# Four fused transformer layers with a mixture of experts: a new written order of the experts, and new weights for ordering the steps of the two attention halves

**Profiler page.** How to read it: one execution, slowest core, us unless ns; L and a number is a source line. 1 busy time by engine, 2 the same in 40 slices (tenths; PEclk the granted TensorE clock), 3 DMA queues, 4 the chain that set the end, 5 groups by cost and what they waited for, 6 DMA issues and landing times. The chain is left out here.

```text
span 3550.4 us, 61837 instructions
## 1 busy us (share of the span) xinstructions
PE 3175.3 (89%) x24016; PEld 2475.3 (70%) x24016; DVE 1568.4 (44%) x4051; ACT 1547.1 (44%) x3403; POOL 874.2 (25%) x991
## 2 busy tenths in 40 slices
PE   6999998889989999875898898869999999998996
PEld 4778776676777767654777787746677767776765
DVE  4544465435555564442100000065455656555533
ACT  3554555535545455341121121135555555554553
POOL 2121233222322233221000000052233434332322
PEclk8999999999999999876999999979999999999998
DMA  8543454444453554723556545364334645355422
GB/s 175 66 57 56 59 87 69 62 61 70 67 78 62 61 80 68 166 40 130 188 191 194 170 166 175 115 101 55 44 58 65 82 59 78 57 75 67 61 44 38
DMA packets 394607, 319.34 MB, mean 90 GB/s; under 512 B 151711, under 2 KB 378271, under 8 KB 394303
## 3 DMA queue, kind: packets, MB, share of 16 engines
q1 hardware_dynamic: 374550, 280.97, 44.4%
q0 software_dynamic: 8272, 23.73, 2.5%
q10 hardware_dynamic: 11493, 10.70, 0.9%
HBM read 134.33 MB, written 37.22 MB: 48 GB/s over the span
## 5 line engine op out<-in xcount | busy, mean ns | idle before, releaser
L1045 DVE TENSOR_REDUCE a_maxima<-a_bank 128x2 f32<-128x512 f32 (+3 forms) x576 | 344.9, 647 | 228.2 <-PE a_bank L668 219.4
L896 ACT ACTIVATE a_prob<-a_bank 128x512 f32<-128x512 f32 (+1 forms) x640 | 338.3, 601 | 176.6 <-PE a_bank L688 171.0
L932 ACT ACTIVATE b_group_hidden<-b_bank,b_b 128x256 f32<-128x256 f32 x312 | 131.0, 471 | 508.2 <-PE b_bank L754 508.2
L896 ACT ACTIVATE c_prob<-c_bank 128x512 f32<-128x512 f32 (+1 forms) x512 | 272.3, 597 | 164.0 <-PE c_bank L688 161.2
L1045 DVE TENSOR_REDUCE c_maxima<-c_bank 128x2 f32<-128x512 f32 (+2 forms) x448 | 263.8, 638 | 128.5 <-PE c_bank L668 127.8
L799 PE MATMUL a_bank<-a_causal_b,keep_identb 128*128 128x256 bf16 (+1 forms) x768 | 253.4, 330 | 63.3 <-DMA a_qs<-a_parts_q 29.5
L754 PE MATMUL b_bank<-b_group_xt,b_w 128*128 128x256 f32 x1248 | 297.8, 400 | 0.8 <-DVE b_group_xt L1086 0.8
L754 PEld LDWEIGHTS b_bank<-b_group_xt,b_w 128*128 128x128 f32 x1248 | 249.0, 202 | 37.9 <-DVE b_group_xt L1086 1.2
L738 PE MATMUL b_bank<-b_w,b_group_hidden 128*128 128x256 f32 x1248 | 273.9, 380 | 0.0
L738 PEld LDWEIGHTS b_bank<-b_w,b_group_hidden 128*128 128x128 f32 x1248 | 238.0, 191 | 32.5
L1086 DVE COPY b_group_xt<-b_bank 128x512 f32<-128x512 f32 x39 | 27.0, 692 | 340.7 <-PE b_bank L754 312.3
(11 more groups left out here) (237 smaller groups left out, 6684.3 us busy)
## 6 DMA issues: line engine op xcount, KB each, us to landing
b_w<-in_L_xattn_e_w SPq DMA_DIRECT2D x78, 1024.0 KB, 8.0
a_qs<-a_parts_q SPq DMA_DIRECT2D x384, 128.0 KB
c_qs<-c_parts_q SPq DMA_DIRECT2D x288, 128.0 KB
a_ks<-a_parts_k SPq DMA_DIRECT2D x192, 128.0 KB
c_ks<-c_parts_k SPq DMA_DIRECT2D x96, 128.0 KB
b_group_x<-sorted_in SPq DMA_DIRECT2D x39, 256.0 KB, 7.2
sorted_out<-b_group_y ACTq DMA_DIRECT2D x39, 256.0 KB, 5.5
sorted_in<-a_zeros SPq DMA_DIRECT2D x8, 1024.0 KB
```

Source lines behind the costliest of these rows:

```text
L896: act.activation(prob[0:rows, first:first + cols], bank[0:rows, 0, 0:cols], ACT.Exp, scale=SCALE).then_inc(k.own(s), 1)
L932: ins = act.activation(hidden[:, f, :], bank[:, 0, j * S:(j + 1) * S], ACT.Gelu, bias=b1[:, f:f + 1])
L1045: v.tensor_reduce(maxima[:, q:q + qn, h:h + n].rearrange("p q h -> p h q"), bank[:, 0, 0:cols].rearrange("p (j q n) -> p j q n", j=n, q=qn ...
```

**Old kernel.**

| | before |
|---|---|
| median of three runs | 3531.7 us (3526.52 to 3534.48) |
| the profiled execution | 3552.23 us, span 3550.4 us |
| PE busy | 3175.3 us (89%) |
| DVE / ACT / POOL busy | 1568.4 / 1547.1 / 874.2 us |
| granted TensorE clock, mean | 0.943 |
| PE busy from 1650 to 2200 us (phase b) | 489.49 of 550 us, clock 0.96 |
| PE busy from 0 to 89 us | 56.05 us, clock 0.85, DMA share 0.87 |
| PE busy from 1000 to 1500 us (phase a) | 454.63 of 500 us, clock 0.96 |
| PE busy from 2400 to 2800 us (phase c) | 383.35 of 400 us, clock 0.98 |

**Task.**

```python
B, S, D, C, H, FF, E, K = 16, 256, 256, 77, 16, 1024, 8, 2
def layer0(x, ctx):                       # norm first
    x = x + mha(ln(x), ln(x), causal=True)
    x = x + mha(ln(x), ctx)
    return x + relu(ln(x) @ w1 + b1) @ w2 + b2
def layer1(x, ctx):                       # norm last, 8 experts, 2 a token
    x = ln(x + mha(x, x, causal=True))
    x = ln(x + mha(x, ctx))
    p = softmax(x @ router_w + router_b)
    topw, topi = top_k(p, 2); topw = softmax(topw)
    h = gelu(einsum("td,edf->etf", x, e_w1) + e_b1)
    eo = einsum("etf,efd->etd", h, e_w2) + e_b2
    return ln(x + combine(eo, topw, topi))
def layer2(x, ctx, mask):                 # norm last, a padding mask
    x = ln(x + mha(x, x, mask)); x = ln(x + mha(x, ctx))
    return ln(x + relu(x @ w1 + b1) @ w2 + b2)
def layer3(x, ctx):
    return ln(x + mha(x, ctx) @ Wo)
```

**Change tried.** In phase b, steps get `behind` entries that fix TensorE's order: the turn of group g stands behind the second quarter of the first matmuls of group g-1; the second quarter of group g stands behind the second matmuls of group g-1; and these stand behind the first quarter of group g. In phases a and c the plan takes every DMA landing as 1.35 times as late, a number by kind of step is added to the urgency, and phase c divides the path by 28 in place of 20. The loads of three sets of weights in phase a go to ScalarE's queue, behind exponentials of the first sequence, in place of SyncE's queue behind the entry of sequences 3 and 5. The arithmetic is the same.

```diff
-    def run(self, phase, per_sequence):
+    def run(self, phase, per_sequence, ahead=None, landing=1.0):
...
-            urgency[k] = s.us + s.lag + max([urgency[n] for n in needs[k]], default=0.0)
+            urgency[k] = s.us + s.lag * (landing if s.landing else 1.0) + max([urgency[n] for n in needs[k]], default=0.0)
         if per_sequence is not None:
-            urgency = {k: way / per_sequence - self.steps[k].b for k, way in urgency.items()}
+            urgency = {k: way / per_sequence - self.steps[k].b + (ahead or {}).get(self.steps[k].kind, 0.0)
+                       for k, way in urgency.items()}
...
-            over[k], land[k] = end, end + s.lag
+            over[k], land[k] = end, end + s.lag * (landing if s.landing else 1.0)
...
-LOADS = {"first": ("sync", 0), "ones": ("scalar", None), "masks": ("scalar", None), 0: ("sync", 0), "bias": ("scalar", None),
-         1: ("sync", 1), "rows": ("sync", 2), "l0_ff": ("sync", 3), 2: ("sync", 5), 3: ("sync", 5)}
+LOADS = {"first": ("sync", ("enter", 0, "a")), "ones": ("scalar", None), "masks": ("scalar", None), 0: ("sync", ("enter", 0, "a")),
+         "bias": ("scalar", None), 1: ("sync", ("enter", 1, "a")), "rows": ("sync", ("enter", 2, "a")),
+         "l0_ff": ("scalar", ("exp", 0, 0, (0, 0))), 2: ("scalar", ("exp", 0, 1, (0, 0))), 3: ("scalar", ("exp", 0, 1, (1, 0)))}
...
+STAGES = {"enters": ("enter", "ctx_load"), "turns": ("turn", "turned"), "projs": ("proj", "high", "rest", "middle", "low", "copy"),
+          "values": ("value_proj", "value"), "shifts": ("shift_high", "shift_rest", "shift_middle", "shift_low", "turn_shift",
+                                                        "turned_shift", "shift_in"),
+          "scores": ("km", "exp"), "pvs": ("pv",), "ends": ("raw", "turn_raw", "recip", "weigh", "turn_normed", "heads"),
+          "outs": ("out", "add"), "ffs": ("ff", "relu"), "gains": ("bias", "gain", "shift")}
+AHEAD = {"a": {"enters": -2.0, "turns": -0.6, "projs": 0.8, "values": -0.4, "scores": 0.1, "pvs": -0.5, "ends": 0.3, "outs": -0.9,
+               "ffs": 3.1},
+         "c": {"enters": 1.9, "projs": 0.2, "shifts": 0.7, "scores": 1.1, "pvs": -0.1, "ends": 0.1, "ffs": -0.7, "gains": -4.3}}
...
-    plan.step("tensor", "group_turn", g, "b", us=0.44, after=[("group_load", g, "b")], takes=["bank"], gives=["x"], x=x, bank=bank)
+    plan.step("tensor", "group_turn", g, "b", us=0.44, after=[("group_load", g, "b")],
+              behind=[("expert", g - 1, "b", 1)] if g else [], takes=["bank"], gives=["x"], x=x, bank=bank)
...
         plan.step("tensor", "expert", g, "b", f, us=1.73,
                   after=[("group_turned", g, "b"), ("w1_load", g, "b")] + ([("expert", g, "b", f - 1)] if f else []),
+                  behind=[("expert_out", g - 1, "b")] if g and f == 1 else [],
...
     plan.step("tensor", "expert_out", g, "b", us=7.0, after=[("gelu", g, "b", FT // 2 - 1), ("w2_load", g, "b")],
+              behind=[("expert", g + 1, "b", 0)] if g + 1 < GROUPS else [],
...
-        plan.run("a", 20.0)
+        plan.run("a", 20.0, ahead_of("a"), 1.35)
...
-        plan.run("c", 20.0)
+        plan.run("c", 28.0, ahead_of("c"), 1.35)
```

More of the change, by code:

```diff
@@ L402 @@
 PHASE_OF = {0: "a", 1: "a", 2: "a", 3: "a", 4: "c", 5: "c", 6: "c"}
-LOADS = {"first": ("sync", 0), "ones": ("scalar", None), "masks": ("scalar", None), 0: ("sync", 0), "bias": ("scalar", None),
-         1: ("sync", 1), "rows": ("sync", 2), "l0_ff": ("sync", 3), 2: ("sync", 5), 3: ("sync", 5)}
+LOADS = {"first": ("sync", ("enter", 0, "a")), "ones": ("scalar", None), "masks": ("scalar", None), 0: ("sync", ("enter", 0, "a")),
+         "bias": ("scalar", None), 1: ("sync", ("enter", 1, "a")), "rows": ("sync", ("enter", 2, "a")),
+         "l0_ff": ("scalar", ("exp", 0, 0, (0, 0))), 2: ("scalar", ("exp", 0, 1, (0, 0))), 3: ("scalar", ("exp", 0, 1, (1, 0)))}
 def start_steps(plan, loads):
     plan.pool("weights", len(LOADS))
-    for name, (queue, entered) in LOADS.items():
+    for name, (queue, step) in LOADS.items():
         plan.step(queue, "load", -1, "a", name, us=0.47 * len(loads["a", name]), lag=4.0, takes=["w"], landing="w",
                   w=("weights", name), transfers=len(loads["a", name]),
-                  behind=[("enter", entered, "a")] if entered is not None else [])
+                  behind=[step] if step else [])
     plan.step("vector", "fill", -1, "a", us=0.5)
@@ L419, in start_steps, with ahead_of @@
     plan.step("vector", "fold", -1, "a", us=0.4, after=[("load", -1, "a", "rows")])
+STAGES = {"enters": ("enter", "ctx_load"), "turns": ("turn", "turned"), "projs": ("proj", "high", "rest", "middle", "low", "copy"),
[6 more added lines that the diff above has]
+         "c": {"enters": 1.9, "projs": 0.2, "shifts": 0.7, "scores": 1.1, "pvs": -0.1, "ends": 0.1, "ffs": -0.7, "gains": -4.3}}
+def ahead_of(phase):
+    return {kind: by for stage, by in AHEAD[phase].items() for kind in STAGES[stage]}
 def weights_in(plan, at):
```

**Predicted.** TensorE was taken to bound all three phases, busy for 3175.3 of 3550.4 us. From 3531.7 us, 55 for phase b and 30 for phase a were taken off, giving 3447 us, range 3395 to 3495.

**Outcome.** The kernel now needs 3.9% less time.

The kernel takes 3390.82 us (median of four runs, 3384.22 to 3396.63) against 3529.11 us before: a ratio of 0.9609 with a 95% interval of 0.9582 to 0.9636, 138 us less.

The account below looks back on a forecast made before the run.

Parts of the forecast that it names:

- that term: Phase b: turning group g inside group g-1 removes waits for rows, about 3.1 us per pair of groups; counted 55 us.
- new waits: Phase b: the feeding queue can make a few, so 55 us is counted where the pairs of groups give 59 us.
- the first that stays: Start of phase b: the wait for rows of 18.3 us, on the way from phase a, was expected to remain.
- one of the two places from which a gain can come: Whole kernel: the change can only win from the 375 us in which TensorE waits and from time at a low clock.
- a third of its waits for queries and context: Phase a: of about 100 us of waits for copied and shifted queries and for the context, 30 us counted as gain.
- Nothing was counted: Phase c: waits called small and scattered, so no gain was put into the sum.
- The forecast's reason: Phase a: a plan expecting later landings puts other work ahead of the waits, and three large loads leave the crowded start.
- The named way to a slower kernel: Phases a and c: sequences collide, drain late, return 25 and 45 us, about 3547 us with phase b's gain; slower: 0.04.

**Why the prediction had the direction and the mechanism of phase b, and missed the size.**

**The main cause, phase b.** Of the 138 us that the change saved, 86 come from phase b, the groups of expert rows. The forecast was that the rows of a group, issued behind a weight load that waits for a buffer, come too late for a turn that the old plan placed right after the second matmuls, and that turning each group inside the one before takes these waits away. That is what happened. With the order of the experts alone the kernel went from 3528.26 to 3442.31 us. With the old order kept on every compute engine and only the rows issued earlier, ahead of the second bias and the second weights, it went to 3453.13 us. The late rows are the cause; two ways to be rid of them give 86 and 75 us. One detail was read too coarsely: the load at which the queue waited was that of the second bias, just ahead of the second weights, 197.9 us in 36 places.

**Where it failed: the size of that term.** It was put at 55 us: 3.1 us of idle time for each of 19 pairs of groups, 59 us, less 4 us for new waits. The new waits did not come, and the idle time was read about rightly: over five profiles with the old order the waits for rows, but for the first that stays, came to 57 to 66 us. The step left out was the clock. The forecast named the time at a low clock as one of the two places from which a gain can come, and then gave it no term. After many of the gaps TensorE went on at 1.2 GHz for a while. Thirty-two matmuls then took 8.76 us in place of 7.07 us, and the same 2656 matmuls of phase b were busy for 584 to 588 us with the gaps and for 559 to 561 us without them, in either order. So the gaps cost some 27 us more than they lasted. Waits and slow matmuls together make phase b 83 to 93 us shorter from profile to profile (644 to 654 against 561 us), and 86 us were timed. By the Trainium skill, "TensorE: Matmul & The Clock Gate", section "HAM oscillation — how this bites in real kernels", a kernel that alternates between short stretches of matmuls and waits for DMA of about 3 to 5 us starts each stretch at the lower clock. The trace agrees in part: the clock was 0.74 in the slice of such a wait and 0.96 over the phase, against 0.99 once the waits were gone, but only after 10 of the 17 gaps ahead of a pair of groups were the matmuls slow, and the gaps here lasted 2.17 to 4.04 us.

**Phase a.** It was put at 30 us, a third of its waits for queries and context. Its old order took 1609 to 1624 us in three profiles, the new one 1576 us, and what the timed 138 us leave for it, after 86 in phase b and some 20 in phase c, is some 30 us. In the same profiles TensorE's waits of all kinds in phase a fell from between 171 and 175 us to 147 us. The size was about right, the way to it was not. The three longest waits for queries fell from 84.1 to 56.5 us, but they fell to 55.8 us as well with the numbers by kind of step alone, where phase a took 1603 us and the kernel gained nothing: these waits don't measure the gain, and that a third of them came out right is luck. Moving three large loads away from the crowded start, later and to ScalarE's queue, brought 4 us alone (3527.81 against 3532.02 us), a ratio of 0.9987 with an interval that reaches past one. By the Trainium skill, "DMA: Bandwidth & Descriptors", section "Issuing engines are not separate DMA queues", another issuing engine saves only the time of issuing; the run with the loads alone agrees in its total, and can't tell the other queue from the later time.

**Phase c.** Nothing was counted, since its waits were small and scattered. Its old order took 1237 to 1247 us in four profiles, its new one 1219 and 1221 us in two, so some 20 us, and TensorE's waits there went from 108 to 87 us. This is the second step that failed: small waits add up, and another order of the same work collected some of them.

**Why phases a and c gained at all.** The forecast's reason was that a plan which expects later landings puts other work ahead of the waits. Alone, that brings no time: with DMA landings planned 1.35 times as late and nothing else, the three waits for queries in phase a fell from 84.1 to 64.0 us and phase a took 1600 us, but phase c took 1263 us and the kernel 3535.62 us against 3528.26 us. With the numbers by kind of step and the 28 of phase c alone it took 3537.63 us, with 1603 us in phase a and 1267 us in phase c. Both phases c are longer than any with the old order. Together the two took 49 us off (3483.15 against 3532.02 us). With 1.30 in place of 1.35 in the finished kernel it took 3424.68 us, and 34 of the 52 us that phases a and c had brought were gone. So no run shows that the numbers describe something of the chip that the old plan had missed; they pick one order out of many that lie some tens of microseconds apart. Why this order is better than its neighbours was not shown, and how good it is among them stays open, since only one neighbour was run, and the 28 of phase c was not tried by itself.

**The other side.** The named way to a slower kernel was that the new orders of phases a and c make sequences collide and give back 25 us in phase a and 45 us in phase c. Each half of the new ordering did lengthen phase c, by 16 to 29 us, and shortened phase a a little; their sum did neither harm. Nothing in the forecast told these cases apart, so that the two paid together was luck for it. Phase b, whose gain doesn't hang on them, carried the forecast of a faster kernel.

**The sum.** The forecast was 3447 us with 3395 as its lower bound, the time 3390.82 us. Of the missing 56 us, 31 lie in phase b (86 less 55), some 20 in phase c, and the rest is within what the phases vary. The three parts, timed alone (the order of the experts, the new ordering of phases a and c, the moved loads), multiply to 0.9759 x 0.9854 x 0.9987 = 0.9604, the ratio of the whole but for 0.0005: if they interact, it is by less than these runs resolve, since each ratio is known to 0.002 or 0.003.

**What to carry to other kernels.**

An idle gap of TensorE that comes back every few tens of microseconds can cost more than its length: compare the same group of matmuls after a gap and without one, 8.76 and 7.07 us here, and add the difference for as many of the gaps as show it, 10 of 17 here. A load that is late although its own buffer is free can be late because of what stands ahead of it in its queue; either its place in the queue or the place of its reader can be moved, and here the two were worth 75 and 86 us. Where a greedy plan orders thousands of steps, judge its parameters by runs of neighbouring values, since a change of 4% in one of them moved this kernel by 34 us, and don't credit a setting with a mechanism by one wait that it shortens: with 84.1 us of waits brought down to 55.8 us, the kernel was no faster.

**What the runs showed of the hardware.**

The gaps before a pair of groups lowered the clock, but not each time, and their length doesn't tell when: in the profile of before, gaps of 2.17, 2.60, 3.24 and 3.33 us were followed by 32 matmuls in 8.76 us, gaps of 2.53, 3.00, 3.39 and 3.49 us by 32 matmuls in 7.07 us; the two longest, 3.75 and 4.04 us, were followed by slow ones. After the first 60 us of the phase there were 17 gaps ahead of a pair, and ten pairs were slow so, 10 x 1.69 = 17 us; most of the rest of the 27 us lies in the first 100 us of the phase, at a clock of 0.89. And an unchanged order is not an unchanged time: phase a, with the same instructions on every engine, took 1624 us in one profiled execution and 1609 and 1612 us in two others, with TensorE busy for 1453, 1433 and 1440 us and waiting for 171 to 175 us in all three. So what varied was how long the same matmuls took, and ten microseconds of difference in one phase between two single profiles say nothing.
